# A gated delta-rule layer with experts: convolutions as diagonal matmuls, predicated copies in place of masks and signs, new orders

## The chip, the cores and the metric

One Trainium2 chip, all 8 cores, one program on each. The batch of 4 sequences of 512 tokens is cut into 8 halves of 256 tokens: each core gives the output of its half, and runs the recurrence over 512 tokens (the core with a first half gets zeros ahead of it). Nothing is exchanged. The metric is the device time in microseconds of the slowest core.

## The reference, cut to what matters

The layer norm of x (4 x 512 x 256) goes into a linear attention with 16 heads of 128, whose result is multiplied by the silu of a mixture of experts and added to x.

```
q, k = l2norm(xn Wq), l2norm(xn Wk);  v = xn Wv             per head, 128 channels
q, k, v = silu(causal depthwise conv of 4 taps)             y[t] = sum_i w[i] x[t-3+i], a weight per channel
beta = sigmoid(xn Wb);  g = -exp(A_log) * softplus(xn Wfa Wfb + dt_bias)
state: S = S*exp(g_t);  err = v_t - k_t S;  S += beta_t k_t err;  o_t = (q_t / sqrt(128)) S
out = rmsnorm(o) * rms_scale * sigmoid(xn Wga Wgb);   s = out Wo
moe = shared expert + the two best of 8 experts, weighted;  result = x + s * silu(moe)
```

## The kernel before

All data are f32. A head is worked channel by channel on the 128 partitions, tokens along the free axis: 512 tokens (four tiles, NT) for k, v and the decay, 256 (two tiles, NO) for q and the output.

A head goes through these steps. **Projections** (q_proj, k_proj, v_proj, f_proj for the decay, gate_proj) by TensorE out of one load of weights. **Norms**: ScalarE squares, TensorE sums over channels by a matmul with ones (q_sum, k_sum), ScalarE takes ln and exp, VectorE multiplies (q_norm, k_norm) into padded tiles. **Convolutions**: the first tap is a ScalarE copy with a scale (tap, L749), three more are VectorE multiply-adds for each of q, k and v (conv, L951); silu follows on ScalarE. V is turned by TensorE (turn_v) and copied (v_tok). **Softplus**: relu + ln(1+y), y = exp(-|.|), where for small y a cubic series replaces the ln; GpSimd makes the series and the sums (series, gap, sums: L362 to L383), VectorE the choice by a compare and a multiply (f_gap, L963). The decays of tokens are then multiplied pairwise in seven levels on GpSimd (tree, L394). **Pair products** (pairs.0 to pairs.6, L526): level l fills the blocks between neighbouring runs of 2^l tokens; between levels VectorE multiplies the decays in (decay_kb L1016, decay_kq L1026), and copies the products out with a mask: keys by a multiply (keep_keys, L999), queries by a predicated copy (keep_queries, L1005). **Solve**: the triangular inverse of each tile is built level by level: x.l (L539) multiplies by pairT, ScalarE copies (L805), update.l multiplies by the inverse so far (L556), VectorE subtracts (update, L1040) and transposes 32-blocks (flip, L1055); start_u (L1035) makes identity minus level 0. **State** over the four tiles: rest, err, state (L578, L590, L596) and out (L609, L611), then a norm with out_sum (L621), and the gate.

Each engine executes its steps in program order. Four strings (PE_ORDER, ACT_ORDER, DVE_ORDER, POOL_ORDER) give that order for one slot; an entry such as v_proj.0@4 is part 0 of step v_proj of the head four ahead of the slot's own. So the work of up to five heads is interleaved in a slot, and the engines meet by semaphores. The slots of two opening heads run first, then the router (logits, a ranking on VectorE, a transpose), then the rest; nine of the expert chunks (chunk_gate, chunk_up L627, chunk_weight L650) fill the last slots. Afterwards a second block does the other expert chunks (L1163, L1169), the output projection (L1152) and the experts' down projection (L1178). Order of TensorE before:

```python
PE_ORDER = """
    k_proj.0@3 chunk_weight.0@3 update.6@1 k_proj.1@3 chunk_weight.2@3 pairs.1@2 chunk_weight.1@3 k_sum@3
    err.0@1 x.1@2 pairs.2@2 update.1@2 out_sum@0 state.0@1 x.2@2 pairs.3@2 update.2@2 chunk_gate.2@4
    rest.1@1 gate_proj@3 x.3@2 pairs.4@2 update.3@2 q_sum@4 chunk_gate.0@4 err.1@1 x.4@2 pairs.5@2
    chunk_up.2@4 state.1@1 v_proj.0@4 update.4@2 v_proj.1@4 chunk_up.0@4 pairs.6@2 x.5@2 rest.2@1
    chunk_gate.1@4 f_proj@4 turn_kb@2 err.2@1 chunk_up.1@4 update.5@2 state.2@1 query_pairs@3 out.2@1
    rest.3@1 q_proj@5 turn_v@3 x.6@2 err.3@1 turn@2 pairs.0@3 out.3@1"""
```

Of the kernel before, what the change touches and what calls it, by code (L numbers as in the profile page):

```python
# [23 lines left out]
TAPS = 4  # L31
HALO = TAPS - 1
QW = HALO + OUT
DT_BIAS = 3 * TAPS
# [19 lines left out]
    k_proj.0@3 chunk_weight.0@3 update.6@1 k_proj.1@3 chunk_weight.2@3 pairs.1@2 chunk_weight.1@3 k_sum@3  # L54
    err.0@1 x.1@2 pairs.2@2 update.1@2 out_sum@0 state.0@1 x.2@2 pairs.3@2 update.2@2 chunk_gate.2@4
    rest.1@1 gate_proj@3 x.3@2 pairs.4@2 update.3@2 q_sum@4 chunk_gate.0@4 err.1@1 x.4@2 pairs.5@2
    chunk_up.2@4 state.1@1 v_proj.0@4 update.4@2 v_proj.1@4 chunk_up.0@4 pairs.6@2 x.5@2 rest.2@1
    chunk_gate.1@4 f_proj@4 turn_kb@2 err.2@1 chunk_up.1@4 update.5@2 state.2@1 query_pairs@3 out.2@1
# [8 lines left out]
    keep_keys.2@2 decay_kb.2@2 update.1@2 decay_kq.2@2 keep_queries.2@2 flip.1@2 state.0@1 conv.1.1@3
    keep_keys.3@2 decay_kb.3@2 chunk_hidden.0@3 update.2@2 keep_queries.3@2 decay_kq.3@2 flip.2@2 rest.1@1
    conv.1.2@3 keep_keys.4@2 decay_kb.4@2 update.3@2 keep_queries.4@2 decay_kq.4@2 conv.1.3@3 q_norm@4
    flip.3@2 keep_keys.5@2 decay_kb.5@2 f_gap@3 decay_kq.5@2 chunk_hidden.1@3 keep_queries.5@2 update.4@2  # L70
    flip.4@2 state.1@1 decay_kb.6@2 decay_kq.6@2 out_norm@0 rest.2@1 gate@0 keys_beta@3 start_kq@3 state.2@1
# [1199 lines left out]
```

## Time and profile before

| | us |
|---|---|
| median of 3 runs (lowest, highest) | 604.57 (603.70, 607.46) |
| the profiled execution, slowest core | 605.4 |
| its other cores | 593.3 to 605.3 |
| TensorE busy (share) | 565.2 (93%) |
| VectorE busy | 469.0 (77%) |
| ScalarE busy | 335.8 (55%) |
| GpSimd busy | 176.5 (29%) |

The profile is one execution, taken on the slowest core. PE is TensorE's matmuls, PEld its weight loads, DVE VectorE, ACT ScalarE, POOL GpSimd, SP the engine that issues the transfers. The shares are means over the whole span; heads run from about 50 us to 558 us, the second block after it. L526 is line 526 of the kernel before.

### The profile page before, as it was taken

Reading aid. Unit: us, or ns where it says so; the run is one execution under the profiler, and the core shown is the slowest. Engines: PE = TensorE matmul, PEld = TensorE weight load, DVE = VectorE, ACT = ScalarE, POOL = GpSimd, SP = SyncE. Lnnn points to the kernel's source line nnn. Section 1 sums busy time; section 2 is a strip of 40 time slices with the busy share of each in tenths; the row PEclk is TensorE's granted clock in tenths of the full one; section 3 lists DMA queues with packets and bytes.
Section 4 is the critical chain, followed back from the end, with each engine's and each line's share of the span. In section 5 each row is a group of like instructions: output and inputs, shape, how many; then the busy total and the mean of one; then the engine's idle time right before and its main releaser. Section 6 shows DMA issues by size and latency. Waiting matters only on the chain. (4 is left out here: it accounts for less than half of the span.)

```text
span 605.4 us, 11291 instructions; the slowest of 8 cores (593.3 to 605.4 us)
## 1 busy us (share of the span) xinstructions
PE 565.2 (93%) x3756; PEld 462.1 (76%) x3756; DVE 469.0 (77%) x1059; ACT 335.8 (55%) x706; POOL 176.5 (29%) x197
## 2 busy tenths in 40 slices
PE   4567999999999999999999999999999999998997
PEld 2224768888888888888888888888888898986686
DVE  2547999898989898989898989998989986443200
ACT  1346575757576666666666666666666654144100
POOL 3026241515151515151515252524242522000000
PEclk9959999999999999999999999999999997698699
DMA  6114141410101010101010101010100000003000
GB/s 149 49 35 138 35 138 36 131 37 25 36 18 36 19 35 19 37 18 36 18 36 19 36 18 36 19 36 19 36 18 2 1 5 1 2 8 132 21 0 18
DMA packets 14088, 22.84 MB, mean 38 GB/s; under 512 B 3664, under 2 KB 9392, under 8 KB 14032
## 3 DMA queue, kind: packets, MB, share of 16 engines
q1 hardware_dynamic: 14032, 22.12, 11.5%
q8 instruction: 32, 0.52, 0.4%
q14 instruction: 24, 0.20, 0.1%
HBM read 21.82 MB, written 0.29 MB: 37 GB/s over the span
## 5 line engine op out<-in xcount | busy, mean ns | idle before, releaser
L526 PE MATMUL pair_p<-KQ,KB 128*128 128x128 f32 (+3 forms) x896 | 121.6, 279 | 2.9 <-DVE KQ L1026 2.1
L526 PEld LDWEIGHTS pair_p<-KQ,KB 128*128 128x128 f32 (+1 forms) x896 | 106.7, 186 | 22.6 <-issue 18.1
L539 PE MATMUL solve_p<-T,pairT 128*128 128x64 f32 x640 | 87.4, 281 | 1.2 <-DVE T L1040 0.9
L539 PEld LDWEIGHTS solve_p<-T,pairT 128*128 128x128 f32 x640 | 80.2, 196 | 10.4 <-issue 8.4
L556 PEld LDWEIGHTS solve_p<-X,U 128*128 128x128 f32 x640 | 80.8, 195 | 6.8 <-issue 6.7
L805 ACT ACTIVATE X<-solve_p 128x256 f32<-128x256 f32 x96 | 36.6, 381 | 86.8 <-PE solve_p L539 85.2
L556 PE MATMUL solve_p<-X,U 128*128 128x64 f32 x640 | 81.9, 272 | 0.0
L379 POOL TENSOR_TENSOR f_fix<-f_series,f_fix 128x512 f32<-128x512 f32 x16 | 24.1, 1506 | 177.3 <-DVE f_fix L963 177.3
L394 POOL TENSOR_TENSOR tree<-tree 128x384 f32<-128x384 f32 (+2 forms) x96 | 63.0, 657 | 37.5 <-ACT tree L756 31.2
L999 DVE TENSOR_TENSOR pairT<-pair_p,masks 128x256 f32<-128x256 f32 x96 | 40.6, 423 | 31.8 <-PE pair_p L526 29.3
L1026 DVE TENSOR_TENSOR KQ<-KQ,tree 128x384 f32<-128x384 f32 x112 | 64.4, 575 | 0.0
L1016 DVE TENSOR_TENSOR KB<-KB,tree 128x256 f32<-128x256 f32 x112 | 56.0, 500 | 5.1 <-PE pair_p L526 5.0
L1055 DVE STREAM_TRANSPOSE U<-T 128x512 f32<-128x512 f32 x64 | 45.1, 704 | 0.6
L482 PE MATMUL proj<-xnT,weights 128*128 128x512 f32 x64 | 35.0, 635 | 4.0 <-DVE pad_q L938 4.0
L951 DVE SCALAR_TENSOR_TENSOR acc_v<-pad_v,par,acc_v 128x512 f32<-128x512 f32 x48 | 35.9, 749 | 2.5 <-ACT acc_v L749 2.4
L362 POOL TENSOR_SCALAR f_series<-f_exp 128x512 f32<-128x512 f32 x16 | 17.1, 1068 | 70.8 <-ACT f_exp L729 70.7
L1040 DVE TENSOR_TENSOR T<-T,solve_p 128x256 f32<-128x256 f32 x80 | 33.3, 416 | 4.7 <-PE solve_p L556 1.5
L951 DVE SCALAR_TENSOR_TENSOR acc_k<-pad_k,par,acc_k 128x512 f32<-128x512 f32 x48 | 35.3, 736 | 1.0 <-ACT acc_k L749 0.8
L468 PE MATMUL proj<-xnT,weights 128*128 128x512 f32 x64 | 35.6, 645 | 0.0
L1005 DVE COPY_PREDICATED AqT<-masks_u,pair_p 128x128 f32<-128x128 uint32 x96 | 32.4, 338 | 0.0
L373 POOL TENSOR_TENSOR f_fix<-f_ln,f_series 128x512 f32<-128x512 f32 x16 | 20.4, 1276 | 36.5 <-DVE f_series L957 34.7
L578 PE MATMUL back_p<-state,KQ 128*128 128x128 f32 x96 | 21.8, 309 | 5.3 <-DVE state L1071 5.3
(181 smaller groups left out, 1102.9 us busy)
## 6 DMA issues: line engine op xcount, KB each, us to landing
weights<-in_wh SPq DMA_DIRECT2D x16, 512.0 KB, 3.3
betaT<-beta_scratch SPq DMA_DIRECT2D x16, 256.0 KB, 3.2
pairT<-in_wo SPq DMA_DIRECT2D x1, 2048.0 KB, 9.0
gate_w<-in_gate_t SPq DMA_DIRECT2D x1, 1760.0 KB, 8.9
up_w<-in_up_t SPq DMA_DIRECT2D x1, 1760.0 KB, 8.5
down_w<-in_down_t SPq DMA_DIRECT2D x1, 1664.0 KB, 9.0
V_tok<-in_x SPq DMA_DIRECT2D x1, 512.0 KB, 4.4
xl<-in_x SPq DMA_DIRECT2D x1, 256.0 KB, 3.0
```

Of the source, the lines that this page charges most:

```text
L394: pool.tensor_tensor(decays(n, l + 1).unsqueeze(2), of[:, :, 0:1], of[:, :, 1:2], ALU.mult).then_inc(s.tree_step, 1)
L468: last = pe.matmul(proj1[:, :], weight(n, HK + i), xnT[:, i, :], start=(i == 0), stop=(i == HK - 1))
L482: last = pe.matmul(proj0[:, :], weight(n, 2 * HK + i), xnT[:, i, :], start=(i == 0), stop=(i == HK - 1))
L526: last = pe.matmul(pair_p[rows, j, 0:64 * parts].rearrange("p (c s l) -> p c s l", c=parts, l=1 << l), KB[:, tokens(j)][:, rows], later, s ...
L539: last = pe.matmul(solve_p[:, j, 0:64].rearrange("p (s l) -> p s l", l=1 << l), pairT[:, n % 2, l, j, :], left(T[:, j:j + 1, :], l)[:, 0, ...
L556: last = pe.matmul(solve_p[:, j, 64:128].rearrange("p (s l) -> p s l", l=1 << l), U[:, n % 2, j, :], X[:, j, :].rearrange("p (s l) -> p s ...
L805: act.activation(X[rows, :, :], solve_p[rows, :, 0:64], ACT.Copy).then_inc(s.solve_drained, 1)
L951: dve.scalar_tensor_tensor(out=acc[:, :], in0=pad[:, i:i + cols], scalar=param(n, TAPS * z + i), in1=acc[:, :], op0=ALU.mult, op1=ALU.add) ...
L999: dve.tensor_tensor(right(pairT[:, n % 2, l, :, :], l), half(pair_p[:, :, :], 0, l), mask_of(masks, l, NT), ALU.mult).then_inc(s.pair_mask ...
L1016: dve.tensor_tensor(early, early, of[:, 0:S // (2 * L), 1:2].broadcast_to([P, S // (2 * L), L]), ALU.mult).then_inc(s.decay_step, 1)
L1026: dve.tensor_tensor(late, late, of[:, :, 0:1].broadcast_to([P, KQT * P // (2 * L), L]), ALU.mult).then_inc(s.decay_step, 1)
L1055: dve.transpose(other, mine).then_inc(s.flipped, 1)
```

## The change

- **Convolutions.** For each head GpSimd multiplies the identity by each tap's weights (12 diagonal matrices, two sets in turn). TensorE convolves by accumulating four matmuls with shifted inputs: conv_q (256 columns, with the gate's projection behind it in the same bank), conv_k (512 columns, in two parts), conv_v (per tile of 128 tokens, with the data as the stationary side and the diagonal as the moving one, so that V comes out with tokens on the partitions). ScalarE's taps, VectorE's multiply-adds, turn_v and v_tok go; silu reads PSUM.
- **Softplus.** ScalarE makes the series by a square with a bias, and a relu that is above zero where y is large; ln goes to PSUM (fv_p, the bank of f_proj and conv_v), and VectorE picks it into the series by a predicated copy. GpSimd keeps one sum (f_sum).
- **Masks and signs.** pairT has two levels in turn in place of twelve buffers, with one half of each tile left zero; ScalarE copies the other half (keep, five levels), with no mask. U0 takes level 0 by a predicated copy with the sign carried by beta, which is now minus the sigmoid; update is a predicated copy with shifted masks (masks_t) instead of a subtraction. Level 0 needs no pairT. err is copied with scale -1. The inverse is turned in solve_p. The output is normed out of PSUM (out_copy goes).
- **Memory and transfers.** Wo has a place of its own and is loaded with the last head's weights. The masks are loaded once as integers, and five more times shifted. A weight load waits for q_conv, k_proj, v_proj and f_proj of the head before the last.
- **Orders.** All four are new; the projections of q and k stand at @4, chunk steps at @1 and @2.

```diff
 PE_ORDER = """
...
+    q_sum@3 err.2@0 x.5@1 turn_kb@1 f_proj@3 update.5@1 query_pairs@2 state.2@0 k_sum@3 out.2@0 pairs.0@2
+    chunk_up.2@1 turn@1 conv_q@3 rest.3@0 chunk_weight.0@1 x.6@1 v_proj.0@3 pairs.1@2 chunk_weight.1@1
+    err.3@0 update.6@1 chunk_weight.2@1 conv_k.0@3 out.3@0 x.1@2 chunk_gate.0@2 v_proj.1@3 err.0@1
+    pairs.2@2 update.1@2 out_sum@0 state.0@1 conv_k.1@3 x.2@2 conv_v.0@3 pairs.3@2 chunk_gate.1@2
+    rest.1@1 conv_v.1@3 update.2@2 conv_v.2@3 chunk_gate.2@2 pairs.4@2 x.3@2 err.1@1 conv_v.3@3
+    update.3@2 chunk_up.0@2 state.1@1 k_proj.0@4 pairs.5@2 x.4@2 q_proj@4 rest.2@1 update.4@2 pairs.6@2
+    chunk_up.1@2 k_proj.1@4"""
 ACT_ORDER = """
...
+    silu_k@2 silu_q@2 keep.4@1 x.3@1 err.1@0 silu_v@2 ln_set@2 keep.5@1 x.4@1 q_square@3 decay@2
+    query_top@1 keep_top@1 k_square@3 err.2@0 x.5@1 kb_tok@1 q_norm@3 f_abs@3 k_norm@3 turned@1 f_exp@3
+    f_relu@3 x.6@1 f_log@3 chunk_silu@1 keep.1@2 err.3@0 solved@1 f_square@3 f_large@3 x.1@2 out_square@0
+    err.0@1 v_copy@3 keep.2@2 out_norm@0 silu_set@3 x.2@2 keep.3@2"""
 DVE_ORDER = """
...
+    decay_kb.4@1 keep_queries.4@1 decay_kq.4@1 update.3@1 state.1@0 flip.3@1 decay_kb.5@1 decay_kq.5@1
+    keep_queries.5@1 rest.2@0 update.4@1 decay_kb.6@1 flip.4@1 decay_kq.6@1 keys_beta@2 start_kq@2
+    query_diag@2 update.5@1 q_norm@3 state.2@0 u0@2 keep_queries.0@2 decay_kb.0@2 decay_kq.0@2 rest.3@0
+    chunk_prod.0@1 chunk_prod.1@1 k_norm@3 flip.0@2 decay_kb.1@2 decay_kq.1@2 keep_queries.1@2 series@3
+    f_pick@3 chunk_prod.2@1 chunk_hidden.0@1 decay_kb.2@2 update.1@2 state.0@1 chunk_hidden.1@1
+    keep_queries.2@2 decay_kq.2@2 chunk_hidden.2@1 flip.1@2 out_norm@0 decay_kb.3@2 decay_kq.3@2
+    keep_queries.3@2 update.2@2 rest.1@1 gate@0 flip.2@2"""
 POOL_ORDER = """
...
+    diag.0@5 diag.2@5 tree@3 diag.1@4 f_sum@4"""
...
+                at_least(sp, s.q_conv, n - 1)
+                at_least(sp, s.k_proj, n - 1)
                 at_least(sp, s.v_proj, n - 1)
-                at_least(sp, s.gate_proj, n - 1)
+                at_least(sp, s.f_proj, n - 1)
...
+                elif n == H - 1:
+                    sp.dma_start(*wo_load).then_inc(k.wo_loaded, 16)
...
+            def f_sum(n):
+                pool.wait_ge(s.f_picked, n + 1)
+                pool.wait_ge(s.f_pos_ready, n + 1)
                 at_least(pool, s.decay_ready, n)
+                pool.tensor_tensor(f_fix[:, :], f_series[:, :], f_pos[:, :], ALU.add).then_inc(s.f_sum_ready, 1)
...
+            def diagonals(n, which):
+                pool.wait_ge(s.consts_loaded, 16 * 3)
+                done, used = ((s.diag_q, s.q_conv), (s.diag_k, s.k_conv), (s.diag_v, s.v_conv))[which]
+                at_least(pool, used, n - 1)
+                for t in range(which * TAPS, (which + 1) * TAPS):
+                    last = pool.tensor_scalar(diag[:, n % 2, t, :], ident[:, :], param(n, t), None, ALU.mult)
+                last.then_inc(done, 1)
...
-            def gate_proj(n):
-                pe.wait_ge(s.k_normed, n + 1)
-                pe.matmul(proj1[:, 0:OUT], weight(n, 3 * HK + 1), gaT[:, :],
-                          start=True, stop=True).then_inc(s.gate_proj, 1)
+            def conv_v(n, j):
+                if j == 0:
+                    pe.wait_ge(s.v_copied, n + 1)
+                    pe.wait_ge(s.diag_v, n + 1)
+                    pe.wait_ge(s.f_picked, n + 1)
+                for t in range(TAPS):
+                    last = pe.matmul(fv_p[:, tokens(j)], pad_v[:, j * P + t:(j + 1) * P + t], diagonal(n, 2, t),
+                                     start=(t == 0), stop=(t == TAPS - 1))
+                if j == NT - 1:
+                    last.then_inc(s.v_conv, 1)
+            def conv_q(n):
+                pe.wait_ge(s.q_normed, n + 1)
+                pe.wait_ge(s.diag_q, n + 1)
+                for t in range(TAPS):
+                    pe.matmul(proj0[:, 0:OUT], diagonal(n, 0, t), pad_q[:, t:t + OUT],
+                              start=(t == 0), stop=(t == TAPS - 1))
+                pe.matmul(proj0[:, OUT:], weight(n, 3 * HK + 1), gaT[:, :], start=True, stop=True).then_inc(s.q_conv, 1)
+            def conv_k(n, i):
+                if i == 0:
+                    pe.wait_ge(s.k_normed, n + 1)
+                    pe.wait_ge(s.diag_k, n + 1)
+                for t in (2 * i, 2 * i + 1):
+                    last = pe.matmul(proj1[:, :], diagonal(n, 1, t), pad_k[:, t:t + S],
+                                     start=(t == 0), stop=(t == TAPS - 1))
+                if i == 1:
+                    last.then_inc(s.k_conv, 1)
...
-            def turn_v(n):
-                pe.wait_ge(s.qkv_ready, 3 * (n + 1))
-                turn_tiles(n, V_AT, vT, range(NT))
...
+                at_least(act, s.f_series_ready, n)
+                act.activation(f_exp[:, :], fv_p[:, :], ACT.Abs, bias=param(n, DT_BIAS)).then_inc(s.f_abs_ready, 1)
...
+            def f_square(n):
+                act.wait_ge(s.f_exp_ready, n + 1)
+                at_least(act, s.f_sum_ready, n)
+                act.activation(f_series[:, :], f_exp[:, :], ACT.Square, bias=bias_square[:, :],
+                               scale=SQUARE_A).then_inc(s.f_square_ready, 1)
+            def f_large_y(n):
+                act.wait_ge(s.f_exp_ready, n + 1)
+                at_least(act, s.f_picked, n)
+                act.activation(f_large[:, :], f_exp[:, :], ACT.Relu,
+                               bias=bias_large[:, :]).then_inc(s.f_large_ready, 1)
...
+                act.activation(fv_p[:, :], f_exp[:, :], ACT.Ln, bias=bias_one[:, :]).then_inc(s.f_ln_ready, 1)
...
+            def keep_keys(n, l):
+                act.wait_ge(s.pair_filled, PAIRS * n + LEVEL_AT + l + 1)
+                at_least(act, s.solve_filled, x_at(n, l - 2) if l > 2 else x_at(n - 1, 6 - l) if n else 0)
+                if n == 0 and l <= 2:
+                    act.wait_ge(s.zeros_set, 1)
+                act.activation(right(pairT[:, l % 2, :, :], l), half(pair_p[:, :, :], 0, l),
+                               ACT.Copy).then_inc(s.pair_kept, 1)
...
-            def conv(n, z, i):
-                pad, acc, cols = ((pad_q, acc_q, OUT), (pad_k, acc_k, S), (pad_v, acc_v, S))[z]
-                dve.wait_ge(first_tap[z], n + 1)
-                if i > 1:
-                    dve.wait_ge(conv_step[z], CONVS * n + i - 1)
-                dve.scalar_tensor_tensor(out=acc[:, :], in0=pad[:, i:i + cols], scalar=param(n, TAPS * z + i),
-                                         in1=acc[:, :], op0=ALU.mult, op1=ALU.add).then_inc(conv_step[z], 1)
...
+            def f_pick(n):
+                dve.wait_ge(s.f_series_ready, n + 1)
+                dve.wait_ge(s.f_large_ready, n + 1)
+                dve.wait_ge(s.f_ln_ready, n + 1)
+                dve.copy_predicated(f_series[:, :], f_large[:, :].bitcast(U32), fv_p[:, :]).then_inc(s.f_picked, 1)
...
-            def keep_keys(n, l):
-                dve.wait_ge(s.pair_filled, PAIRS * n + LEVEL_AT + l + 1)
+            def keep_queries(n, l):
                 if l:
-                    at_least(dve, s.solve_filled, SOLVES * (n - 2) + 2 * l - 1 if n >= 2 else 0)
+                    dve.wait_ge(s.pair_kept, KEPT * n + l)
                 else:
-                    at_least(dve, s.U_set, n - 1)
-                if n == l == 0:
-                    dve.wait_ge(s.zeros_set, 1)
-                dve.tensor_tensor(right(pairT[:, n % 2, l, :, :], l), half(pair_p[:, :, :], 0, l),
-                                  mask_of(masks, l, NT), ALU.mult).then_inc(s.pair_masked, 1)
...
-            def start_u(n):
-                dve.wait_ge(s.pair_masked, LEVELS * n + 1)
-                at_least(dve, s.err_filled, NT * (n - 1))
-                dve.tensor_tensor(U[:, n % 2, :, :], ident[:, :].unsqueeze(1).broadcast_to([P, NT, P]),
-                                  pairT[:, n % 2, 0, :, :], ALU.subtract).then_inc(s.U_set, 1)
+            def first_u(n):
+                dve.wait_ge(s.pair_filled, PAIRS * n + LEVEL_AT + 1)
+                at_least(dve, s.solve_filled, update_at(n - 1, 1) if n else 0)
+                at_least(dve, s.flipped, FLIPS * (n - 1) + 1 if n else 0)
+                if n == 0:
+                    dve.wait_ge(s.zeros_set, 3)
+                    dve.wait_ge(s.masks_loaded, 16 * TOP)
+                dve.copy_predicated(right(U0[:, :, :], 0), mask_of(masks_u, 0, NT),
+                                    half(pair_p[:, :, :], 0, 0)).then_inc(s.U_set, 1)
             def update(n, l):
-                dve.wait_ge(s.solve_filled, SOLVES * n + 2 * l)
-                dve.tensor_tensor(left(T[:, :, :], l), left(T[:, :, :], l), half(solve_p[:, :, :], 1, l),
-                                  ALU.subtract).then_inc(s.solve_drained, 1)
+                dve.wait_ge(s.solve_filled, update_at(n, l))
+                dve.copy_predicated(left(T[:, :, :], l), mask_of(masks_t, l, NT),
+                                    half(solve_p[:, :, :], 1, l)).then_inc(s.solve_drained, 1)
```

## Rows read from the trace of the kernel before

**Rows 1.** Head of the page and part 1, busy time of each engine.
```profile
span 605.4 us, 11291 instructions; the slowest of 8 cores (593.3 to 605.4 us)
...
PE 565.2 (93%) x3756; PEld 462.1 (76%) x3756; DVE 469.0 (77%) x1059; ACT 335.8 (55%) x706; POOL 176.5 (29%) x197
```

**Rows 2.** Table of stretches: busy us (records) per engine, clock, DMA share, GB/s.
```profile
200.00:440.00 240.00, 237.15 (x1733) 198.27 (x1732) 220.09 (x486) 155.92 (x335) 85.08 (x95) 1.00 0.08 27
```

**Rows 3.** TensorE's time line (start, us, group): first pairs, heads 0, 9, 14, 15.
```profile
52.65 1.14 PE L526 MATMUL pair_p<-KQ,KB 128*128 128x64 f32 x8 [0.85 <-ACT V_tok L776]
...
323.16 1.06 PE L526 MATMUL pair_p<-KQ,KB 128*128 128x64 f32 x8
...
473.21 1.07 PE L526 MATMUL pair_p<-KQ,KB 128*128 128x64 f32 x8
...
503.86 1.07 PE L526 MATMUL pair_p<-KQ,KB 128*128 128x64 f32 x8
```

**Rows 4.** TensorE's time line inside one slot; count of records after x.
```profile
306.70 1.11 PE L526 MATMUL pair_p<-KQ,KB 128*128 128x64 f32 x8
307.65 1.00 PE L556 MATMUL solve_p<-X,U 128*128 128x64 f32 x8
308.49 0.66 PE L453 MATMUL ssq_p<-rnorm_q,ones 128*128 128x259 f32 x2
...
316.07 1.02 PE L461 MATMUL proj<-faT,weights 128*128 128x512 f32 x2
316.94 0.49 PE L505 MATMUL pair_p<-ident,KB 128*128 128x128 f32 x3
...
318.60 0.61 PE L498 MATMUL pair_p<-kq,KB 128*128 128x128 f32 x4
319.05 0.39 PE L609 MATMUL o_p<-KQ,state 128*128 128x128 f32 x2
319.27 0.39 PE L611 MATMUL o_p<-AqT,err 128*128 128x128 f32 x2
320.07 0.49 PE L578 MATMUL back_p<-state,KQ 128*128 128x128 f32 x2 [0.41 <-DVE state L1071]
...
321.27 0.60 PE L505 MATMUL pair_p<-ident,vT 128*128 128x128 f32 x4
321.80 0.68 PE L543 MATMUL solve_p<-T,pairT_top 64*64 64x64 f32 x8
...
324.51 1.02 PE L468 MATMUL proj<-xnT,weights 128*128 128x512 f32 x2
325.46 0.68 PE L560 MATMUL solve_p<-U,X 64*64 64x64 f32 x8
```

**Rows 5.** Chain that ended last (start, us, what), tail.
```profile
575.98 6.91 PE y L1152 x32
```

**Rows 6.** Groups by form on VectorE, 200 to 440 us: busy, mean ns, idle before.
```profile
L999 DVE TENSOR_TENSOR pairT<-pair_p,masks 128x256 f32<-128x256 f32 x48 | 20.3, 424 | 11.2 <-PE pair_p L526 9.7
L951 DVE SCALAR_TENSOR_TENSOR acc_v<-pad_v,par,acc_v 128x512 f32<-128x512 f32 x24 | 17.9, 744 | 0.1
...
L1005 DVE COPY_PREDICATED AqT<-masks_u,pair_p 128x128 f32<-128x128 uint32 x48 | 16.3, 339 | 0.0
...
L951 DVE SCALAR_TENSOR_TENSOR acc_q<-pad_q,par,acc_q 128x256 f32<-128x256 f32 x24 | 11.4, 477 | 0.0
...
L963 DVE SCALAR_TENSOR_TENSOR f_fix<-f_exp,f_fix 128x512 f32<-128x512 f32 x8 | 5.5, 684 | 0.0
```

**Rows 7.** The same view, ScalarE and GpSimd.
```profile
L805 ACT ACTIVATE X<-solve_p 128x256 f32<-128x256 f32 x40 | 15.2, 381 | 35.0 <-PE solve_p L539 34.3
...
L362 POOL TENSOR_SCALAR f_series<-f_exp 128x512 f32<-128x512 f32 x8 | 9.1, 1138 | 26.5 <-ACT f_exp L729 26.5
```

**Rows 8.** TensorE's time line at the start, the router's transpose.
```profile
31.76 0.59 PE L431 MATMUL o_p<-ident,routed 128*8 128x128 f32 x2 [5.47 <-DVE routed L930]
```

**Rows 9.** Table of stretches near the end, core 7.
```profile
507.00:525.00 18.00, 18.00 (x79) 16.54 (x78) 8.29 (x22) 2.10 (x7) 0.00 (x0) 0.54 0.00 1
```

More of the change, by code:

```diff
@@ L53 @@
 PE_ORDER = """
[L54 to L58, printed above, removed]
@@ L67 @@
[L67 to L71, printed above, removed]
@@ new lines, with run @@
+    f_pick@3 chunk_prod.2@1 chunk_hidden.0@1 decay_kb.2@2 update.1@2 state.0@1 chunk_hidden.1@1
+    keep_queries.2@2 decay_kq.2@2 chunk_hidden.2@1 flip.1@2 out_norm@0 decay_kb.3@2 decay_kq.3@2
+    keep_queries.3@2 update.2@2 rest.1@1 gate@0 flip.2@2"""
+POOL_ORDER = """
+    diag.0@5 diag.2@5 tree@3 diag.1@4 f_sum@4"""
+def run(order, slots, steps):
+    order = [entry.split("@") for entry in order.split()]
+    for slot in slots:
+        for step, ahead in order:
+            n = slot + int(ahead)
+            name, *which = step.split(".")
+            if n in (range(H, H + TURNS_LEFT) if name.startswith("chunk") else range(H)):
+                steps[name](n, *map(int, which))
@@ L278, in tokens, with x_at, update_at @@
         return slice(j * P, (j + 1) * P)
+    def x_at(n, l):
+        return SOLVES * n + (2 * l - 1 if l < TOP else SOLVES - 1)
+    def update_at(n, l):
+        return x_at(n, l) + 1
+    TURN_AT = SOLVES - 2
     FIRST = -max(int(entry.split("@")[1]) for entry in (PE_ORDER + ACT_ORDER + DVE_ORDER + POOL_ORDER).split())
     OPENING, HEADS = range(FIRST, FIRST + 2), range(FIRST + 2, H + TURNS_LEFT)
-    def run(order, slots, steps):
-        order = [entry.split("@") for entry in order.split()]
-        for slot in slots:
-            for step, ahead in order:
-                n = slot + int(ahead)
-                name, *which = step.split(".")
-                if n in (range(H, H + TURNS_LEFT) if name.startswith("chunk") else range(H)):
-                    steps[name](n, *map(int, which))
     def chunk_of(n, i):
@@ L419, in _, with late @@
             pe.wait_ge(s.consts_set, 1)
+            def late(j):
+                return slice((FO + j) * P, (FO + j + 1) * P)
             def route_logits():
@@ L650, in chunk_weights @@
                 pe.matmul(chunk_p[i][:, 0:OUT], sel[:, cols], weightT[:, :], start=True, stop=True).then_inc(chunk_weight[i], 1)
-            steps = dict(q_proj=q_proj, q_sum=q_sum, f_proj=f_proj, k_proj=k_proj, k_sum=k_sum, v_proj=v_proj,
-                               gate_proj=gate_proj, query_pairs=query_pairs, turn_v=turn_v, turn_kb=turn_kb,
+            steps = dict(q_proj=q_proj, q_sum=q_sum, f_proj=f_proj, k_proj=k_proj, k_sum=k_sum, v_proj=v_proj, conv_v=conv_v,
+                               conv_q=conv_q, conv_k=conv_k, query_pairs=query_pairs, turn_kb=turn_kb,
                                pairs=pair_products, x=level_x, update=level_update, turn=turn_inverse,
```

321 lines of the change are left out of this document (148 added, 173 removed).

## The prediction

> **What bounds the kernel now.** I read the page's head first, then the table of stretches, the time line of TensorE over one slot, the groups of instructions by form, and last the two ends of the run. The head shows two engines that are nearly full, TensorE and VectorE [rows 1]. The stretch from 200 to 440 us, eight heads, shows it without the ends: of 240 us TensorE is busy 237.15, VectorE 220.09, ScalarE 155.92, GpSimd 85.08 [rows 2], that is 29.6, 27.5, 19.5 and 10.6 us for each head's slot of 30 us. The slot is taken from the first pair product of successive heads: 323.16 and, five heads later, 473.21, so 30.01 us; and from 52.65 (head 0) to 503.86 (head 15) it is 451.2 us for fifteen slots, 30.1 us each [rows 3].
>
> A busy share of TensorE can be flattering, because the ends of its matmuls are modelled. What it can give is better read from the distance between starts. There: an f32 matmul is two records. Two records with 512 columns stand 0.87 us before the next start (316.07 to 316.94), 0.43 us each; a group of eight with 64 columns takes 0.84 (307.65 to 308.49) or 0.95 (306.70 to 307.65); four with 128 columns 0.45 (318.60 to 319.05) [rows 4]. In the tail, 32 records with 256 columns take 6.91 us, 0.216 each [rows 5]: half of a 512-column record. So the time goes with the columns, and below 128 columns it stays at 0.105 us a record. Adding up a slot at these prices gives what it lasts; the only wait in it that the trace marks is 0.41 us behind VectorE's state (the start at 320.07 comes 0.80 us after that at 319.27 would have been followed by 0.22) [rows 4], so 0.57 us. TensorE is the bound, and it is a bound of streaming, with VectorE some 2.5 us behind it.
>
> **What the change costs TensorE.** Per head it adds, all in f32:
> conv_q, four taps of 256 columns, eight records: 8 x 0.216 = 1.7 us [rows 5]. The gate projection that is now inside it was there before and is no cost.
> conv_k, four taps of 512 columns in two groups of four records: 4 x 0.87 = 3.5 us; at the dearest row for such records, k_proj's 0.95 for two (324.51 to 325.46), 3.8 [rows 4].
> conv_v, four tiles of four taps with 128 columns, 32 records: at 0.45 for four, 3.6 us; the bounds are the 0.84 and 0.95 for eight, 3.4 and 3.8 [rows 4].
> It removes turn_v, four transposes: 0.53 us (321.27 to 321.80) [rows 4].
> The sum is 8.8 - 0.5 = 8.3 us a head (8.0 to 8.8). Nothing of it lies under other work, as TensorE's own matmuls are what the slot is made of. For 16 heads it is 133 us.
>
> **What the change takes off the others.** VectorE loses nine convolution steps (three of 0.744 us, three of about the same for the keys, three of 0.477, together 5.9), six keep_keys of 0.424 (2.5), start_u (0.68) and the gap (0.68): 9.8 us. It gets U0's predicated copy (0.34 for 128 elements [rows 6], so 0.34 to 0.68 for 256), f_pick (512 elements: 0.68 to 1.36), and five updates that become predicated copies (0.42 by keep_keys, an ordinary pass of this size out of PSUM, at most 0.68): 1.0 to 3.4 us [rows 6]. It comes to about 20 us in a slot that TensorE makes longer, so it falls out of the race. What this gives back is only what TensorE waited for it: up to the 0.57 us, of which I count half, 0.3, because the state's chain (matmul, copy, matmul, VectorE, matmul) stays as it is.
> ScalarE loses three first taps, the copies of V and of the output, some 3 us, and gets five keeps of 0.381 and a square and a relu of twice the elements, so at most 0.76 each [rows 7], some 3.4: 20 us as before. GpSimd loses five passes over 512 elements and gets one back and twelve diagonals. A TENSOR_SCALAR of 512 elements takes 1.14 us [rows 7]; a diagonal has a quarter of the elements, so each lies between 0.28 and 1.14: 3.4 to 14 us, beside a present 10.6. It stays below 20 of some 38 us and is asked for a slot ahead. All of this is hidden by TensorE; without that cover the worst case would be GpSimd's, and still no bound.
>
> **Moved steps and new waits.** The matmuls of conv_v wait for f_picked, since they share a bank with f_proj, f_log and f_pick; behind them on TensorE stand update.3 and everything after. From f_proj to conv_v.0 the new order has some 20 us of TensorE's work, while the chain abs, exp, relu, log, square, relu, series, pick is eight operations of about 0.7 us. conv_q has 6 to 7 us between q_sum and itself against three operations of at most 0.7 us, conv_k as much. A solve level had 3.5 us from x to x (three groups at 0.9, one copy, one update, one flip); in the new order the levels stand 5 to 7 us apart. So I see no new wait that must bind, and give 0 for it, with 1 us a slot as the upper bound. SP's weight load waits for more semaphores (the load of the masks stands ahead of it only at the start); the last of them is set in the first half of a slot and the weights are needed more than a slot later: nothing, and if it came late, k_proj would wait at the end of the slot. The load of Wo no longer waits for the solver; nothing waited for it at the tail.
>
> **Sum.** The slot grows by 8.3 - 0.3 = 8.0 us, to 38.1. Between the first pair products of heads 0 and 15 lie fifteen slots. Fourteen grow by 8.0: 112. The last one has no q_proj and k_proj any more (0.9 + 1.9) and loses the six chunk projections that stood in it before (0.87 each), so against 30.7 measured it becomes about 35: +4.6. The start: the projections of head 0 that filled the time before the router's transpose (TensorE idles 5.47 us there [rows 8]) come after it, and conv work of head 0 is in front of the first pair product, but head 0's k_proj comes sooner: +3 (0 to +10). The end: the six chunk projections come back, 5.2, and x.6, turn and the last state steps of a head stand later, 2: +7. In all 605.4 + 112 + 4.6 + 3 + 7 = 732, and the profiled execution stands 0.8 above the median of three (604.57): 731. I take **730**.
> Bounds: with the cheapest rows (8.0), the full 0.57 and another 1 us that groups may close up now that VectorE is early, the slot grows by 6.4, the last one by 2, start and end by 4: 605.4 + 90 + 2 + 4 = 701. With the dearest (8.8), no wait returned and 1 us of new waits it grows by 9.8, the last one by 5, start and end by 15: 605.4 + 137 + 5 + 15 = 762. A stretch at the low clock (1.2 GHz), as this core has near the end (79 records in 18 us at a granted clock of 0.54, where the 1733 records of the middle 240 us make 130 in 18 us) [rows 2, 9], costs or returns up to 9 us; it falls inside these bounds.
>
> **Rivals.**
> A, TensorE has hidden room. Its weight loads are busy 198.27 of 240 us [rows 2], so 5.2 us of a slot have no load. If matmuls could fill these, a slot would grow by 8.3 - 5.2 = 3.1 us: 605.4 + 47 + 7 = 659. Against it: the free time of the weight loads lies under the 512-column records, which are 0.43 us long with a load of 0.19, and it is columns that conv_q and conv_k add. Chance 0.05.
> The Trainium skill's page "Perfetto Trace Analysis", section "Identifying the Most-Contended Engine", says that the matmul busy share is no good measure of TensorE's room and that the share of weight loading is; here the one says 99% and the other 83%, and by it the sum would be rival A's. The starts agree with the first.
> B, faster: VectorE, not TensorE, sets the slot, through the hand-overs after each of its steps. VectorE sheds about 8 us; the slot would fall to ScalarE's and TensorE's rest, 22 us, and the kernel to 605.4 - 14 x 8 = 493. For it speaks VectorE's 27.5 us. It decides only if more than 8 us of TensorE's slot were waiting that the added matmuls can fill; the trace marks 0.57. Chance 0.02, and 0.01 for the point between, no change.
> C, slower yet: the new order has a wait of the in-order engines in each slot, most likely conv_v behind f_pick, which stands behind flip and two decays on VectorE and behind three foreign copies on ScalarE. At 3 us a slot it is 732 + 15 x 3 = 777. Chance 0.08.
> The forecast, TensorE streaming at 37 to 39 us a slot, has 0.84.
>
> **Range and chances.** The forecast's own bounds are 701 and 762; with rounding 700 to 760 leaves out A, B and C and a little of the forecast. A change of under 1%, 6 us, could not be told from none here. Faster by over 1%: B, 0.02. Within 1%: 0.01. Slower: forecast, A and C, 0.97.
>
> **What would show it.** In the changed kernel the first pair products of heads five apart should stand about 190 us apart (37 to 39 each); two records of conv_k 0.86 to 0.96 us, a group of conv_v 0.84 to 0.95, the whole of conv_q with the gate 2.1 to 2.3. VectorE should be busy about 20 us a slot, ScalarE 20, GpSimd 9 to 15, and TensorE without marked waits of over 1 us a slot. The forecast is wrong if 512-column records come closer than 0.43 us, or if TensorE idles for several us a slot behind f_fix's or fv_p's writers.

## The result and the profile after

| | us |
|---|---|
| after, median of 4 runs (lowest, highest) | 700.76 (699.6, 703.0) |
| before beside it, median of 4 runs | 604.13 (603.11, 607.46) |
| ratio, 95% interval | 1.158 (1.151 to 1.165) |
| the profiled execution after, slowest core | 701.2 |
| its other cores | 695.4 to 698.5 |

The change makes the kernel 16% slower: by the ratio it is 604.13 x 1.158 = 699.7 us, by its own runs 700.8. The forecast was 730 within 700 to 760: the direction was right, the size 30 us too large, and the time lies at the range's lower bound, by the ratio just below it. The head of the page, busy time of each engine, and the granted clock in 40 slices, kernel after:

```profile
span 701.2 us, 12596 instructions; the slowest of 8 cores (695.4 to 701.2 us)
...
PE 676.0 (96%) x4460; PEld 559.6 (80%) x4460; DVE 358.2 (51%) x821; ACT 347.8 (50%) x738; POOL 195.6 (28%) x327
...
PEclk9799999999999999999999999999999999999998
```

TensorE has 704 records more than before [rows 1], 44 a head: 8 + 8 + 32 of the three convolutions less 4 of turn_v. VectorE fell from 469.0 to 358.2. The table of stretches, same columns as [rows 2], kernel after:

```profile
200.00:440.00 240.00, 240.00 (x1687) 202.14 (x1685) 134.37 (x297) 131.07 (x283) 75.94 (x125) 1.00 0.08 23
```

TensorE is now busy in all of the 240 us, VectorE in 134.37 where it had 220.09 [rows 2]. The starts of the first pair products (start, length, group) of heads 0, 8, 13, 14 and 15, time line of TensorE, kernel after:

```profile
50.83 1.07 PE L562 MATMUL pair_p<-KQ,KB 128*128 128x64 f32 x8
...
341.73 1.07 PE L562 MATMUL pair_p<-KQ,KB 128*128 128x64 f32 x8
...
527.81 1.07 PE L562 MATMUL pair_p<-KQ,KB 128*128 128x64 f32 x8
...
565.03 1.07 PE L562 MATMUL pair_p<-KQ,KB 128*128 128x64 f32 x8
...
598.47 1.14 PE L562 MATMUL pair_p<-KQ,KB 128*128 128x64 f32 x8
```

From head 8 to head 13 it is 186.1 us, 37.2 a slot, where [rows 3] had 150.05 and 30.0. Head 0 starts at 50.83 (52.65 before), the last slot (565.03 to 598.47) takes 33.4 (30.7), and what follows head 15 takes 102.7 (101.5). So the 96 us are almost all in the slots. Inside one, the same view:

```profile
304.29 0.39 PE L647 MATMUL o_p<-AqT,err 128*128 128x128 f32 x2
304.51 1.07 PE L562 MATMUL pair_p<-KQ,KB 128*128 128x64 f32 x8
305.42 0.60 PE L606 MATMUL solve_p<-ident,T 128*128 128x128 f32 x4
305.85 1.90 PE L514 MATMUL proj<-pad_q,diag 128*128 128x256 f32 x8
307.58 0.59 PE L516 MATMUL proj<-gaT,weights 128*128 128x256 f32 x2
...
311.72 1.98 PE L524 MATMUL proj<-pad_k,diag 128*128 128x512 f32 x4
313.54 0.38 PE L645 MATMUL o_p<-KQ,state 128*128 128x128 f32 x2
...
320.12 1.00 PE L578 MATMUL solve_p<-T,pairT 128*128 128x64 f32 x8
320.96 1.11 PE L504 MATMUL fv_p<-diag,pad_v 128*128 128x128 f32 x8
321.91 1.06 PE L562 MATMUL pair_p<-KQ,KB 128*128 128x64 f32 x8
```

conv_q takes 1.73 us (305.85 to 307.58), half of conv_k 1.82 (311.72 to 313.54), the first quarter of conv_v 0.95 (320.96 to 321.91). Over six slots, from head 7 (304.51) to head 13, the distances from each such group to the next start sum to 1.73 + 3.54 + 3.68 = 8.95 us a slot. An o_p<-AqT,err now stands 0.22 us before the next start (304.29 to 304.51); the one in [rows 4] had 0.80 behind it, with a marked wait for VectorE's state. What follows it is another step than before: the new order has pairs.0 there and not rest.3. An x group (L578) goes on after 0.84 (320.12 to 320.96).

The ends, where the granted clock (the column before the last two) matters; before, then after. The last line of each block is the end on a core whose granted clock there was 0.96, core 1 before and core 0 after:

```profile
0.00:52.65 52.65, 28.73 (x75) 14.08 (x75) 23.95 (x75) 23.16 (x43) 14.54 (x14) 0.84 0.34 93
52.65:503.86 451.21, 442.51 (x3220) 369.59 (x3221) 413.86 (x904) 289.56 (x612) 161.93 (x184) 1.00 0.10 34
503.86:605.40 101.54, 93.91 (x465) 78.43 (x463) 31.18 (x81) 23.07 (x53) 0.00 (x0) 0.84 0.09 27
...
503.03:593.30 90.27, 82.66 (x465) 69.29 (x463) 30.90 (x81) 23.05 (x53) 0.00 (x0) 0.96 0.10 30
```

```profile
0.00:50.83 50.83, 33.79 (x116) 20.00 (x117) 17.36 (x64) 20.08 (x37) 21.59 (x38) 0.90 0.33 91
50.83:598.47 547.64, 547.31 (x3843) 460.72 (x3841) 309.35 (x677) 299.56 (x641) 174.01 (x290) 1.00 0.11 32
598.47:701.20 102.73, 94.90 (x504) 78.87 (x503) 31.51 (x81) 28.21 (x60) 0.00 (x0) 0.93 0.02 6
...
597.65:697.40 99.75, 91.67 (x504) 76.72 (x503) 31.54 (x81) 28.21 (x60) 0.00 (x0) 0.96 0.02 7
```

### The profile page after: what moved, and what is told of

Same layout as the page of the kernel before. It is cut to its first block and busy times, and to the rows that moved or that the text cites. A ratio compares the mean times of both kernels' runs of the same rounds, so it can differ in the third digit from the quotient of the medians.

```text
span 701.2 us, 12596 instructions; the slowest of 8 cores (695.4 to 701.2 us)
## 1 busy us (share of the span) xinstructions
PE 676.0 (96%) x4460; PEld 559.6 (80%) x4460; DVE 358.2 (51%) x821; ACT 347.8 (50%) x738; POOL 195.6 (28%) x327
## 5 line engine op out<-in xcount | busy, mean ns | idle before, releaser
L396 POOL TENSOR_SCALAR diag<-ident,par 128x128 f32<-128x128 f32 x192 | 126.7, 677 | 150.4 <-PE fv_p L504 142.2
L578 PEld LDWEIGHTS solve_p<-T,pairT 128*128 128x128 f32 x640 | 79.2, 192 | 8.7 <-issue 8.5
L578 PE MATMUL solve_p<-T,pairT 128*128 128x64 f32 x640 | 80.4, 268 | 0.2 <-DVE T L1085 0.2
L846 ACT ACTIVATE pairT<-pair_p 128x256 f32<-128x256 f32 x80 | 31.2, 390 | 94.4 <-PE pair_p L562 92.5
L504 PE MATMUL fv_p<-diag,pad_v 128*128 128x128 f32 x512 | 68.8, 278 | 0.0
L1085 DVE COPY_PREDICATED T<-masks_t,solve_p 128x256 f32<-128x256 uint32 x80 | 39.4, 492 | 57.4 <-PE solve_p L594 57.4
L377 POOL TENSOR_TENSOR f_fix<-f_series,f_pos 128x512 f32<-128x512 f32 x16 | 20.3, 1267 | 155.8 <-DVE f_series L1014 155.8
L504 PEld LDWEIGHTS fv_p<-diag,pad_v 128*128 128x128 f32 x512 | 62.1, 192 | 0.5 <-issue 0.5
L524 PE MATMUL proj<-pad_k,diag 128*128 128x512 f32 x128 | 61.8, 605 | 0.0
L524 PEld LDWEIGHTS proj<-pad_k,diag 128*128 128x128 f32 x128 | 21.9, 190 | 17.3 <-issue 16.3
L492 PE MATMUL ssq_p<-xnT,weights 128*128 128x512 f32 x64 | 34.9, 627 | 0.0
L477 PE MATMUL proj<-xnT,weights 128*128 128x512 f32 x64 | 34.3, 618 | 0.0
```

Of the source, the lines that this page charges most:

```text
L396: last = pool.tensor_scalar(diag[:, n % 2, t, :], ident[:, :], param(n, t), None, ALU.mult)
L504: last = pe.matmul(fv_p[:, tokens(j)], pad_v[:, j * P + t:(j + 1) * P + t], diagonal(n, 2, t), start=(t == 0), stop=(t == TAPS - 1))
L524: last = pe.matmul(proj1[:, :], diagonal(n, 1, t), pad_k[:, t:t + S], start=(t == 0), stop=(t == TAPS - 1))
L578: last = pe.matmul(solve_p[:, j, 0:64].rearrange("p (s l) -> p s l", l=1 << l), pairT[:, l % 2, j, :], left(T[:, j:j + 1, :], l)[:, 0, :, ...
L1085: dve.copy_predicated(left(T[:, :, :], l), mask_of(masks_t, l, NT), half(solve_p[:, :, :], 1, l)).then_inc(s.solve_drained, 1)
```

## The experiments

Theory 1: TensorE streams, so the slot grows by the price of the added matmuls less what lay idle in it. Theory 2: it is the change's other part, the new orders, waits and copies, that costs, and the matmuls partly hide. As the result had come out smaller than forecast, a second question was what gave back more than expected: added matmuls that fill waits (1a), or VectorE's relief (1b). Ratios are to the kernel before, run beside each on the same chip (medians 607.59 and 607.74).

**One tap of four.** The kernel after, with one of four taps in each convolution; the other three taps are left out of the computation.

```diff
-                for t in range(TAPS):
+                for t in range(1):
...
-                for t in (2 * i, 2 * i + 1):
+                for t in ((), (0,))[i]:
```

> The changed kernel with one tap in place of four in each of its three convolutions (one matmul each for q and k, one for each tile of v); the other three taps are left out, so the result is not the reference's. Theory 1, TensorE streams without a pause and nothing else is near: a slot loses 3 x 0.43 + 3 x 0.87 + 12 x 0.225 = 6.6 us of 37.1 and becomes 30.5 us; the kernel 701 - 15 x 6.6 = 602 us (596 to 608). Theory 2, the new orders and waits would bind next (conv_v behind f_pick, or GpSimd's diagonals, which stay): the slot stops falling at 32 us or more and the kernel stays at 625 us or above.

609.73 us, ratio 1.006 (1.002 to 1.010). The stretch of eight heads, then rows of the time line of TensorE:

```profile
200.00:440.00 240.00, 239.79 (x1743) 205.16 (x1743) 159.88 (x359) 157.35 (x339) 95.50 (x152) 1.00 0.09 28
```

```profile
307.72 0.44 PE L504 MATMUL fv_p<-diag,pad_v 128*128 128x128 f32 x2
308.00 1.06 PE L562 MATMUL pair_p<-KQ,KB 128*128 128x64 f32 x8
```

Eight slots of this kernel last 31.06 us each, 6.2 less than in the kernel after, where 6.6 had been expected. The convolutions here cost 0.43 (conv_q), 0.87 (conv_k) and 4 x 0.28 (conv_v: 307.72 to 308.00), 2.4 us against 8.95, so 6.2 of 6.5 us went with the matmuls. Everything else of the change is in this kernel, and it is no faster than before. The price is that of the matmuls; theory 2 fell for the kernel after. The kernel also bears on the second question: its slot has 1.9 us more of matmuls than before (2.4 less turn_v's 0.5) and is 0.9 longer (31.06 against 30.16), so some 1.0 us is returned with the new orders already when few matmuls are added.

**More matmuls, old everything else.** The kernel before, with projections, sums, query pairs and turn_v issued twice (the first result is overwritten): some 8.3 us more of TensorE a slot, VectorE untouched.

```diff
                 for i in range(HK):
+                    pe.matmul(proj0[:, 0:QW], weight(n, i), xnT[:, i, S - QW:S], start=True, stop=True)
+                for i in range(HK):
                     last = pe.matmul(proj0[:, 0:QW], weight(n, i), xnT[:, i, S - QW:S],
...
-                for j in range(NO):
+                for j in (*range(NO), *range(NO)):
                     last = pe.matmul(pair_p[:, j, :], KB[:, tokens(FO + j)], kq[:, tokens(NT + j)],
```

> The kernel before with matmuls of the existing kinds issued twice, their first result overwritten (projections, sums, query pairs, the turn of v): TensorE gets 8.3 us more per slot, with 512-column records as the main part; VectorE keeps its convolutions. Theory 1, TensorE's streaming is the bound before and after: the slot grows from 30.1 to 37.8 or 38.4 us and the kernel to 715 to 725 us; what it is above the changed kernel's 701 is what the relief of VectorE and the rest of the change return. Theory 2, VectorE was the bound before: the kernel stays under 625 us.

716.47 us, ratio 1.178 (1.171 to 1.186). The stretch of eight heads, then rows of the time line of TensorE:

```profile
200.00:440.00 240.00, 240.00 (x1590) 191.78 (x1589) 174.36 (x391) 126.29 (x272) 67.61 (x80) 1.00 0.08 22
```

```profile
311.54 1.06 PE L508 MATMUL pair_p<-kq,KB 128*128 128x128 f32 x8
...
312.65 0.39 PE L621 MATMUL o_p<-AqT,err 128*128 128x128 f32 x2
312.88 0.39 PE L588 MATMUL back_p<-state,KQ 128*128 128x128 f32 x2
...
325.66 1.00 PE L549 MATMUL solve_p<-T,pairT 128*128 128x64 f32 x8
326.50 1.11 PE L536 MATMUL pair_p<-KQ,KB 128*128 128x64 f32 x8
```

The slot is 37.29 us, less than the 37.8 to 38.4 expected: +7.1 for 8.2 added by the starts, so 1.1 came back with VectorE's work as large as before (174.36 of 240 us are 27 of 37.3). The marked wait is gone: rest.3 (L588) follows 0.23 us behind o_p<-AqT,err (312.65 to 312.88). Between the state's matmuls and rest.3 stand the query pairs, which here take 0.89 us (311.54 to 312.43) in place of 0.45. The state's pass on VectorE also comes sooner behind its matmuls, 1.03 us (311.26 to 312.29) in place of 1.35 (318.33 to 319.68). An x group goes on after 0.84 (325.66 to 326.50).

**Light VectorE, old everything else.** The kernel before, with its nine convolution passes over 8 columns in place of 256 or 512; the rest of the convolution is left out.

```diff
-                dve.scalar_tensor_tensor(out=acc[:, :], in0=pad[:, i:i + cols], scalar=param(n, TAPS * z + i),
-                                         in1=acc[:, :], op0=ALU.mult, op1=ALU.add).then_inc(conv_step[z], 1)
+                dve.scalar_tensor_tensor(out=acc[:, 0:8], in0=pad[:, i:i + 8], scalar=param(n, TAPS * z + i),
+                                         in1=acc[:, 0:8], op0=ALU.mult, op1=ALU.add).then_inc(conv_step[z], 1)
```

> The kernel before with VectorE's nine convolution steps per head cut from 256 or 512 columns to 8; the rest of the convolution is left out. VectorE loses some 5.3 us per slot, TensorE nothing. Theory 1 as forecast, only half of the marked 0.57 us wait comes back: 604 - 15 x 0.3 = 600 us. Theory 1b, an early VectorE also closes the small gaps between TensorE's groups, which is where the changed kernel got the 1.4 us a slot that the forecast did not give: 604 - 15 x 1.2 to 1.4 = 583 to 586 us. Theory 2, VectorE is the bound: the slot falls by 5 us and the kernel to 530 us.

611.23 us, ratio 1.008 (1.005 to 1.012). The stretch of eight heads, then rows of the time line of TensorE:

```profile
200.00:440.00 240.00, 236.75 (x1727) 197.69 (x1727) 191.10 (x488) 155.83 (x333) 80.82 (x96) 1.00 0.09 28
```

```profile
303.84 1.08 PE L539 MATMUL solve_p<-T,pairT 128*128 128x64 f32 x8
304.75 1.11 PE L526 MATMUL pair_p<-KQ,KB 128*128 128x64 f32 x8
...
320.79 0.39 PE L611 MATMUL o_p<-AqT,err 128*128 128x128 f32 x2
321.59 0.49 PE L578 MATMUL back_p<-state,KQ 128*128 128x128 f32 x2 [0.41 <-DVE state L1071]
```

And of VectorE:

```profile
319.69 1.58 DVE L980 TENSOR_TENSOR KQ<-kq,tree 128x768 f32<-128x768 f32 x1
321.20 0.34 DVE L1071 SCALAR_TENSOR_TENSOR state<-state,tile_decay,back_p 128x128 f32<-128x128 f32 x1
```

VectorE lost 29 us of 220.09, that is 3.6 a slot in place of the 5.3 expected, as a pass over 8 columns still takes some 0.22 us. The slot stayed at 30.16, the number that the kernel before gives by the same eight slots. The x group still takes 0.91 (303.84 to 304.75) and the wait for the state is still marked 0.41. Relief of VectorE's convolutions returns nothing: 1b fell in that form. The rows of VectorE show a limit of this experiment. The state's pass (321.20) starts when start_kq (L980, 1.58 us) ends, a pass that stands ahead of it in VectorE's order and was not lightened; in the kernel before it is the same (start_kq at 318.17 for 1.58 us, state at 319.68). So the marked wait is in part VectorE's queue, and what a shorter start_kq, or one behind the state, would return was not tried.

**The rest of the change alone.** The kernel before with the predicated pick, the copies into zeroed halves, ScalarE's keeps and series, and without diagonal matmuls and new orders (the new steps stand where the replaced ones stood). Of its edits, the shortest:

```diff
-                dve.tensor_tensor(left(T[:, :, :], l), left(T[:, :, :], l), half(solve_p[:, :, :], 1, l),
-                                  ALU.subtract).then_inc(s.solve_drained, 1)
+                dve.copy_predicated(left(T[:, :, :], l), mask_of(masks_t, l, NT),
+                                    half(solve_p[:, :, :], 1, l)).then_inc(s.solve_drained, 1)
```

> The kernel before with the rest of the change and no diagonal matmuls: keys kept by ScalarE copies into zeroed halves (five levels), U0 and the updates as predicated copies, the sign in beta, softplus by square, relu and predicated pick with one GpSimd sum; convolutions stay on ScalarE and VectorE, orders are the old ones with the steps put in. VectorE loses about 2.6 us a slot, ScalarE gets about 3 and stands at 22.5 of 30. Theory 1, only TensorE counts: 598 to 604 us. Theory 1b, an early VectorE closes gaps: 585 to 598 us, below both kernels. Rival: the copies on ScalarE come between the solver's copies and make TensorE wait, over 610 us.

619.03 us, ratio 1.022 (1.015 to 1.030). Two stretches (the second near the end), then rows of the time line of TensorE:

```profile
200.00:440.00 240.00, 235.09 (x1710) 196.26 (x1709) 200.52 (x433) 177.69 (x386) 45.81 (x64) 1.00 0.10 28
500.00:560.00 60.00, 59.95 (x380) 53.13 (x380) 32.24 (x78) 27.43 (x61) 5.16 (x8) 0.86 0.09 24
```

```profile
311.20 1.08 PE L537 MATMUL solve_p<-T,pairT 128*128 128x64 f32 x8 [0.20 <-DVE T L1057]
...
328.98 0.49 PE L577 MATMUL back_p<-state,KQ 128*128 128x128 f32 x2 [0.41 <-DVE state L1088]
```

GpSimd fell from 85.08 to 45.81 and VectorE to 200.52, ScalarE rose to 177.69, and the slot is 30.48, +0.3. Theories 1 and 1b both missed, and the time is the rival's, over 610 us. But the second wait that has come (x at 311.20) is marked for VectorE's T, whose predicated copy takes 0.73 us there (at 310.33), and not for ScalarE's copies; the old wait (0.41) stands. 15 x 0.3 = 5 us of the 11; the rest is not in the slots. The granted clock from 500 to 560 us is 0.86 here, but what sets the ends apart from run to run was not isolated.

**One exchange of two steps.** The kernel before, with q_proj, whose inputs are ready long before, put between the state's matmuls and the one that waits for VectorE.

```diff
-    rest.3@1 q_proj@5 turn_v@3 x.6@2 err.3@1 turn@2 pairs.0@3 out.3@1"""
+    q_proj@5 rest.3@1 turn_v@3 x.6@2 err.3@1 turn@2 pairs.0@3 out.3@1"""
```

> The kernel before with two steps of TensorE's order exchanged: q_proj of the head five ahead comes before rest.3 instead of behind it, so that its 0.88 us stand in the 0.57 us in which TensorE waits for VectorE's state once a slot. Theory, the wait is one of latency and any matmul fills it: the slot falls from 30.0 to 29.5 us and the kernel by 15 x 0.5 = 8 us, ratio 0.985 to 0.99. Rival, the later rest.3 delays err.3, out.3 and the norm behind it and the wait turns up there: slot and time as before, ratio 1.00.

602.90 us, ratio 0.988 (0.980 to 0.995), against 607.74 beside it. Time line of TensorE:

```profile
315.53 0.39 PE L611 MATMUL o_p<-AqT,err 128*128 128x128 f32 x2
315.75 1.04 PE L443 MATMUL proj<-xnT,weights 128*128 128x259 f32 x4
316.63 0.38 PE L578 MATMUL back_p<-state,KQ 128*128 128x128 f32 x2
```

q_proj follows o_p<-AqT,err after 0.22, and rest.3 has no wait. Eight slots take 29.61 each, 0.55 less than before: the marked 0.41 (0.57 by the starts) is covered by 0.88 us of TensorE work that does not depend on the state.

**VectorE's load put back into the kernel after.** Thirteen passes of 512 elements over constants, into a part of hidden that is written anew before it is read, spread over VectorE's order.

```diff
-    query_diag@2 update.5@1 q_norm@3 state.2@0 u0@2 keep_queries.0@2 decay_kb.0@2 decay_kq.0@2 rest.3@0
+    query_diag@2 ballast@0 update.5@1 q_norm@3 state.2@0 u0@2 keep_queries.0@2 decay_kb.0@2 decay_kq.0@2 ballast@0 rest.3@0
...
+                wide = ones[:, :].unsqueeze(1).broadcast_to([P, NT, P])
+                dve.scalar_tensor_tensor(out=hidden[:, FM - 2:FM, :].rearrange("p a n -> p (a n)").rearrange(
+                    "p (j t) -> p j t", t=P), in0=wide, scalar=ones[:, 0:1], in1=wide, op0=ALU.mult, op1=ALU.add).then_inc(s.ballast_step, 1)
```

> The changed kernel with 13 extra VectorE passes of 512 elements in each slot on data nobody reads (a multiply-add as the old convolution's, some 0.7 us each, 9 us a slot, about what the change took off); they stand behind steps of the chains. Theory, VectorE's relief is worth nothing here, and the time the forecast missed was returned by the matmuls standing in the gaps of the solver's chain: VectorE at 29 of 37 us, slot 37.1 to 37.3, kernel 698 to 704 us. Rival, VectorE's lateness costs TensorE its group starts: the slot goes back to 38.3 us or more, the kernel to 716 us or above.

719.94 us, ratio 1.181 (1.171 to 1.191). Stretch of core 0, whose span is 702.0 us (697.4 in the kernel after):

```profile
200.00:440.00 240.00, 240.00 (x1694) 202.68 (x1693) 187.05 (x381) 131.24 (x282) 91.02 (x128) 1.00 0.08 23
```

VectorE is back at 187.05 of 240 us, 29 of a slot, more than before; the slot stays at 37.2 (first pair products of successive heads at 302.16 and 339.39). That part of the expectation held. The total did not: the ratio is 1.181 against 1.158. The slower cores (713 to 719 us) have a mean granted clock of 0.96 to 0.98 where core 0 has 0.99; core 1's is 0.79 from 580 to 640 us, in the last slots and the drain. Part of it is the load's: from the first pair product of head 15 to the end core 0 takes 104.7 us (597.33 to 702.0), where core 0 of the kernel after takes 99.75, both at a granted clock of 0.96. There the load costs 5 us. The rest goes with the lower granted clock of the slower cores, and why they had it is open.

## Why the prediction was right in its direction and too large

**The bound: right.** TensorE streams without pause (547.31 of 547.64 us between the first pair products of heads 0 and 15), VectorE 20.8 us, ScalarE 20.3 and GpSimd 11.7 a slot of 37.1 (the forecast had 20, 20 and 9 to 15). Taking the matmuls away takes the loss away, adding others brings it.

**The price of the matmuls: right.** 8.95 us against 8.8: conv_q 1.73 (1.7), conv_k 3.54 (3.5), conv_v 3.68 (3.6); less turn_v, 8.4 (8.3).

**What is returned: the step that failed.** The forecast counted 0.3 us a slot, half of the 0.57 us behind the state, "because the state's chain (matmul, copy, matmul, VectorE, matmul) stays as it is". Between the second and the fifteenth first pair product a slot takes 482.5 / 13 = 37.1 us after and 391.7 / 13 = 30.1 before: +7.0, so 1.4 us came back of 8.4. By the distances between starts, summed by group over seven to nine slots of each kernel, the groups that changed are:

| per slot, us | before | after | one tap | more matmuls | light VectorE |
|---|---|---|---|---|---|
| o_p<-AqT,err (the wait behind it) | 1.02 | 0.45 | 0.45 | 0.45 | 1.02 |
| five x groups | 4.52 | 4.20 | 4.28 | 4.30 | 4.53 |
| rest, err and state groups | 2.72 | 2.51 | 2.50 | 2.48 | 2.71 |
| six pair groups | 5.60 | 5.38 | 5.39 | 5.60 | 5.60 |

The wait came back whole, not half: rest.3 now starts 5.0 us behind the state's matmuls (302.98 to 308.02) where it started 1.7 behind them (318.33 to 320.07), so that other work of TensorE covers the chain. The x groups and the small ones show gaps of 0.02 to 0.07 us each that no line marks; the forecast took them for streaming ("Adding up a slot at these prices gives what it lasts"). The table's rows make 1.3 of the 1.4 us; projections and sums return another 0.2, and the update groups and the query pairs take as good as that back. The first three rows fall nearly as much when only matmuls are added, and as much with one tap in the new order, and not at all when VectorE's convolutions are lightened: it is work of TensorE between a step and the one that needs its result that closes them. Whether this work is there by added matmuls or by the new order can't be told apart in the kernel after, as each does it alone. The pair groups' 0.2 came with neither experiment on the kernel before, but is there with one tap; the new order is the likely cause, and was not tried alone. The forecast's lower bound had "another 1 us that groups may close up now that VectorE is early": the size was there, for a reason that the light VectorE does not bear out. Over 13 slots this step is 13 of the 30 us.

**The first interval** was to grow by 8.0 and grew by 2.8 (28.87 to 31.70): TensorE had been idle 2.5 us of it (26.41 busy of 28.87), and that was filled. Another 1.1 us is x.6 and turn of head 0: before, they stand ahead of the second first pair product (80.42 to 81.52), in the new order behind it. The forecast put such later steps down at the end (+2) and did not take them off here. The remaining 1.6 us were not traced to a step. **The last slot** grew by 2.8 (+4.6 foretold).

**Start.** The forecast's +3 came out as -1.8. From 30 us to the first pair product TensorE was busy 14.58 of 22.65 us before, and 20.83 of 20.83 after. The idle time at the router's transpose was not what was filled: the transpose now comes at 28.16 behind 7.08 us of idle time, where it came at 31.76 behind 5.47 [rows 8]. It comes 3.6 us earlier, as q_sum, v_proj and f_proj of head 0 now stand behind it. Head 0's convolutions then went into idle time behind the transpose, which the forecast left out. The granted clock from 30 us on was also higher, 0.88 against 0.62, and how much of the gain is the clock's was not separated.

**End.** The +7 came out as +1.2, and here the small size is luck of the clock, not anything that the forecast had reasoned. The granted clock was 0.84 before and 0.93 after: taken as a share of time at 1.2 GHz, 2 x 0.16 x 101.5 = 32 us against 2 x 0.07 x 102.7 = 14 us, of which half is lost, so by this estimate 9 us came back, about the "up to 9 us" of the forecast. Other cores of the same two executions bear it out: at a granted clock of 0.96 the end takes 90.27 us before (core 1) and 99.75 after (core 0), +9.5. So at one clock the end was forecast some 2 us too small, and the clock hid it.

Start, first interval, middle, last and end are -4.8, -5.2, -13.2, -1.8 and -5.8: 732 becomes 701.2.

**The rivals.** A (hidden room, slot +3.1) fell: the slot grew by 7.0. The Trainium skill's page "Perfetto Trace Analysis", section "Identifying the Most-Contended Engine", judges TensorE's headroom by the matmul work done against the peak and by the share of weight loading. By that share this trace differs: it is 202.14 of 240 us, 84%, while TensorE has no room left. B (VectorE the bound) fell twice, by light VectorE before and loaded VectorE after, both with the slot unchanged. C (a new stall in every slot) fell: TensorE is idle 0.33 of the 547.64 us after, though the rest of the change alone, in the old order, does bring a small wait, which the added matmuls or the new order cover.

## What to carry to other kernels

Work moved onto the engine that streams costs its whole price less the waits and gaps that it happens to fill. Relief of another engine is worth nothing unless what is taken off stands ahead of a step that the streaming engine waits for: look in that engine's own time line for what stands there. Read the price from distances between starts, and add up the gaps between starts of like groups, not only the marked waits. Here independent work in the one marked wait, by an exchange of two steps, gave back 0.55 us a slot and 1.2% (0.5 to 2.0), where the change as a whole lost 16%. Forecast the start and the end from the idle time that is there, and keep the clock's share in the range.
